# Attention with score and stack products on parts of TensorE's rows, two heads or pairs side by side

### What does this kernel compute?

```python
q = feature_map(x @ Wq.T); k = feature_map(x @ Wk.T); v = x @ Wv.T   # (b, t, 16, 16) each
q = q * D ** (-0.5)
attn = einsum('bqhd,bkhd->bhqk', q, k) ** 2
attn = where(tril, attn, 0)
o = einsum('bhqk,bkhd->bqhd', attn, v)
z = attn.sum(-1)
o = o / (z + EPS)
return o.reshape(b, t, 256) @ Wo.T
```

### Which lines change?

A group now has four score steps, one per block of keys. Each runs four products, two heads by two pairs: a head uses 64 of the 128 rows, its 64 rows of the key stack and of the query stack, and each head has a bank of its own; two sets of two banks take turns. The query stack has no zeros any more (256 columns per pair instead of 512), and VectorE copies it in one instruction on 128 rows. A stack product takes only the 32 rows of its pair; the two pairs of a group are issued alternately, into two banks. ScalarE does two squares per step, and GpSimd one mask of 512 elements per diagonal step. Three banks are shared in turn instead of four; the result of `V` moves to a score bank. The step order has two `R` per group, a `P` after every score step, `O` after step 2, and the third transposition `C` of the start stands between the two `R`.

```diff
@@ -684,10 +684,8 @@
 W3 = KH * 4 * HID
-SCORES = [(0, PRE), (1, PRE), (None, NT - 1)] + [(i, j) for j in range(PRE) for i in range(PAIRS3)]
-
-P_ORDER = [*range(PRE, NT), *range(PRE)]
-NS = len(SCORES)
+KEYS = [*range(PRE, NT), *range(PRE)]
+NS = len(KEYS)
 LAST_AT = (NT - 1) * 2 * OWN
 AT = LAST_AT + 2 * P
@@ -785,13 +783,13 @@
     with ExitStack() as ctx:
         c = Core(nc, ctx, "attn1")
         bank = [c.ps(f"bank{i}", [P, 512]) for i in range(8)]
-        qk_bank, score_bank, pv_bank = bank[4:8], bank[4:7], bank[7]
+        qk_bank, score_bank, pv_bank = bank[4:8], (bank[3:5], bank[5:7]), bank[7]
         own = range(PRE, NT)
         Q_ORDER = [*own, *range(PRE)]
-        P_AT, T_AT, O_AT = (2, 3, 4, 5), 1, 5
+        T_AT, O_AT = 1, 2
         def steps():
             yield "X", 0, 0
@@ -804,19 +802,16 @@
             yield "C", 1, 0
             yield "D", 1, 0
             yield "R", 0, 0
+            yield "C", 2, 0
             yield "R", 0, 1
-
-            yield "C", 2, 0
-            yield "R", 0, 2
-            yield "R", 0, 3
             yield "D", 2, 0
             for n in range(NG):
                 for i in range(NS):
                     yield "S", n, i
-                    if i < 4 and n + 1 < NG:
+                    if i < 2 and n + 1 < NG:
                         yield "R", n + 1, i
-                    if n and i in P_AT:
-                        yield "P", n - 1, P_AT.index(i)
+                    if n:
+                        yield "P", n - 1, i
                     if n >= 2 and i == T_AT:
                         yield "T", n - 2, 0
                     if n == NG - 1 and i == O_AT:
@@ -843,7 +838,7 @@
         qn = c.sb("qn", [P, NT, 2 * HID])
         vp = c.over("vp", vp_at, [P, NT, H3, 32])
         c_hi, c_lo = c.sb("c_hi", [P, 3, TOK], F32R), c.sb("c_lo", [P, 3, TOK], F32R)
-        stack_q = c.sb("stack_q", [P, 2, PAIRS3, 2, OWN], F32R)
+        stack_q = c.sb("stack_q", [P, 2, PAIRS3, OWN], F32R)
         stack_k = c.sb("stack_k", [P, 2, PAIRS3, TOK], F32R)
         at = c.sb("at", [P, 2, PAIRS3, AT])
         pvs = c.sb("pvs", [P, OWN])
@@ -887,22 +882,23 @@
                 "X": [(("x", k), prep.s_lo, k + 1) for k in range(KH)],
                 "W": [(("v", n), s_vp, n + 1)],
                 "C": [(("c", n), s_clo, n + 1)],
-                "R": [(("r", n, part), s_stack["qk"[part >= 2]], (2 * n + part % 2 + 1) * (1 if part >= 2 else 2))],
+                "R": [(("r", n, part, i), s_stack["qk"[part % 2]], PAIRS3 * n + i + 1) for i in range(PAIRS3)],
                 "T": [(("t", n), s_o, n + 1)],
                 "O": [(("o", n), s_olo, n + 1)],
-                "V": [(("w", t), addn.s_sum, t + 1) for t in range(NO)] * (n == 0),
             }.get(what, []):
                 released[key] = sem, count
                 order.append(key)
         place = {key: i for i, key in enumerate(order)}
         def shared(*key):
-            return bank[place[key] % 4]
+            return bank[place[key] % 3]
         def claim(pe, *key):
-            if place[key] >= 4:
-                pe.wait_ge(*released[order[place[key] - 4]])
+            if place[key] >= 3:
+                pe.wait_ge(*released[order[place[key] - 3]])
             return shared(*key)
+
+        out_bank = score_bank[0]
         def columns(t):
@@ -911,16 +907,23 @@
         def features(t):
             return slice(0 if t >= PRE else H3, 2 * H3)
-        def at_of(n, i):
-
-            pair, j = SCORES[i]
-            if pair is None:
-                return at[:, n % 2, :, LAST_AT:AT].rearrange("p a (h q) -> p a h q", h=2)
-            return at[:, n % 2, pair, j * 2 * OWN:(j + 1) * 2 * OWN].rearrange("p (h q) -> p h q", h=2)
-
-        def rows_of(slot):
-
-            return slice(slot * P // 2, (slot + 1) * P // 2)
+        def at_of(n, i, h=None):
+
+            j = KEYS[i]
+            size = OWN if j < NT - 1 else P
+            whole = at[:, n % 2, :, j * 2 * OWN:j * 2 * OWN + 2 * size].rearrange("p a (h q) -> p a h q", h=2)
+            return whole if h is None else whole[:, :, h, :]
+
+        def wait_squares(eng, m):
+
+            eng.wait_ge(s_at, 2 * (m + 1))
+
+        def scores_of(n, i, h):
+            size = OWN if KEYS[i] < NT - 1 else P
+            return score_bank[(NS * n + i) % 2][h][:, 0:PAIRS3 * size].rearrange("p (a q) -> p a q", a=PAIRS3)
+
+        def head_rows(h):
+            return slice(h * P // 2, (h + 1) * P // 2)
         @block.sync
         def _(sp):
@@ -953,15 +956,11 @@
                     pool.affine_select(out=m, in_=m, compare_op=ALU.not_equal, fill=1.0, base=0,
                                        pattern=[[-D3, heads], [-1, D3]], channel_multiplier=1).then_inc(s_const, 1)
-            pool.memset(stack_q[:, :, :, :, :].bitcast(F32), 0.0).then_inc(s_const, 1)
             for what, n, part in steps():
-                if what == "S" and SCORES[part][1] >= PRE:
-                    pool.wait_ge(s_at, NS * n + part + 1)
-                    whole = at_of(n, part)
-                    if SCORES[part][0] is None:
-                        diag, mask = whole, tri[:, :].unsqueeze(1).unsqueeze(1).broadcast_to([P, PAIRS3, 2, P])
-                    else:
-                        diag, mask = whole[:, :, 0:P], tri[:, :].unsqueeze(1).broadcast_to([P, 2, P])
+                if what == "S" and KEYS[part] >= PRE:
+                    wait_squares(pool, NS * n + part)
+                    diag = at_of(n, part)[:, :, :, 0:P]
+                    mask = tri[:, :].unsqueeze(1).unsqueeze(1).broadcast_to([P, PAIRS3, 2, P])
                     pool.tensor_tensor(diag, diag, mask, ALU.mult).then_inc(s_mask, 1)
             for i, (e, cols) in enumerate(AHEAD_PIECES[:ON_POOL]):
@@ -1002,26 +1001,13 @@
                 if what == "D":
                     act.wait_ge(s_cf, n + 1)
                     act.activation(c_hi[:, n, :], shared("c", n)[:, :], ACT.Copy).then_inc(s_chi, 1)
-                if what == "R" and part < 2:
-                    act.wait_ge(s_rf, 4 * n + part + 1)
-                    if n == 0 and part == 0:
-                        act.wait_ge(s_const, 20)
-                    if n >= 2:
-                        act.wait_ge(s_sc, NS * (n - 1))
-                    for slot in range(2):
-                        act.activation(stack_q[rows_of(slot), n % 2, part, slot, :],
-                                       shared("r", n, part)[rows_of(slot), 0:OWN], ACT.Copy)\
-                           .then_inc(s_stack["q"], 1)
                 if what == "S":
                     if n >= 2:
                         act.wait_ge(s_pv, n - 1)
-                    m = NS * n + part
-                    act.wait_ge(s_sc, m + 1)
-                    out = at_of(n, part)
-                    src = score_bank[m % 3][:, :]
-                    src = src.rearrange("p (a h q) -> p a h q", a=2, h=2) if SCORES[part][0] is None else \
-                        src.rearrange("p (h q) -> p h q", h=2)
-                    act.activation(out, src, ACT.Square, scale=D3 ** -0.5).then_inc(s_at, 1)
+                    act.wait_ge(s_sc, NS * n + part + 1)
+                    for h in range(2):
+                        act.activation(at_of(n, part, h), scores_of(n, part, h), ACT.Square, scale=D3 ** -0.5)\
+                           .then_inc(s_at, 1)
                 if what == "P" and n == NG - 1 and part == NT - 1:
                     for e, cols in AHEAD_PIECES:
@@ -1071,12 +1057,16 @@
                 if what == "D":
                     dve.wait_ge(s_chi, n + 1)
                     dve.tensor_tensor(c_lo[:, n, :], shared("c", n)[:, :], c_hi[:, n, :], ALU.subtract).then_inc(s_clo, 1)
-                if what == "R" and part >= 2:
-                    dve.wait_ge(s_rf, 4 * n + part + 1)
+                if what == "R":
                     if n >= 2:
                         dve.wait_ge(s_sc, NS * (n - 1))
-                    dve.tensor_copy(stack_k[:, n % 2, part - 2, :], shared("r", n, part)[:, :])\
-                       .then_inc(s_stack["k"], 1)
+                    dve.wait_ge(s_rf, 2 * n + part + 1)
+                    for i in range(PAIRS3):
+                        src = shared("r", n, part, i)
+                        if part:
+                            dve.tensor_copy(stack_k[:, n % 2, i, :], src[:, :]).then_inc(s_stack["k"], 1)
+                        else:
+                            dve.tensor_copy(stack_q[:, n % 2, i, :], src[:, 0:OWN]).then_inc(s_stack["q"], 1)
                 if what == "P" and part == NT - 1:
                     dve.wait_ge(s_pv, n + 1)
                     if n:
...
@@ -1159,54 +1149,49 @@
                 if what == "R":
                     if n == 0 and part == 0:
                         pe.wait_ge(s_const, 19)
-                    out = claim(pe, "r", n, part)
-                    pair = 2 * n + part % 2
-                    chunk, first = pair // 4, 2 * (pair % 4)
-                    pe.wait_ge(s_clo, 1 if part < 2 else chunk + 2)
```

(71 more changed lines are left out.)

### Where does the old version spend its time?

One profiled execution on the slowest core, in us unless ns is written; L12 is line 12 of the kernel. 1 busy time (PEld: TensorE's weight loads), 2 busy tenths in 40 slices (PEclk: granted clock), 3 DMA queues, 4 the chain that ended last, 5 costly groups with the idle time before them and its releaser, 6 DMA issues.

```text
span 252.5 us, 4336 instructions; the slowest of 8 cores (250.4 to 252.5 us)
## 1 busy us (share of the span) xinstructions
PE 229.7 (91%) x1535; PEld 190.0 (75%) x1535; DVE 169.4 (67%) x362; ACT 155.8 (62%) x307; POOL 135.0 (53%) x172
## 2 busy tenths in 40 slices
PE   7799999997899896889898899989999799999992
PEld 7688878896476665568677654568999699999991
DVE  3786483878678999859556334384547967776785
ACT  6557876526547877783347988847487084567440
POOL 5126573556309776657870444585573445875502
PEclk9999999999999999979999999999999999999999
DMA  5997000000000000002997000000005354260001
GB/s 130 333 354 250 4 1 3 0 3 0 2 3 0 1 0 0 1 3 75 292 319 314 0 0 3 1 3 0 1 3 189 103 211 156 93 252 3 0 1 42
DMA packets 3333, 19.88 MB, mean 79 GB/s; under 512 B 1008, under 2 KB 1264, under 8 KB 2032
## 3 DMA queue, kind: packets, MB, share of 16 engines
q1 hardware_dynamic: 3312, 19.61, 23.1%
HBM read 19.34 MB, written 0.26 MB: 78 GB/s over the span
## 4 chain that ended last, share of the span: by engine, by line
PE 57%; DVE 19%; ACT 9%; POOL 6%; issue 4%; DMA 3%; POOLq 1%; SPq 0%; ACTq 0%; DVEq 0%
PE ffn_bank L83 7%; PE ffn_bank L85 6%; PE ffn_bank L84 6%; PE attn_bank L83 5%; PE ffn_bank L96 4%; PE attn_bank L85 4%; PE attn_bank L84 4%; PE attn_bank L1213 3%; PE attn_bank L1195 3%; DMA attn_staged<-w 3%; POOL all_w_lo L324 2%; DVE ffn_square_up L1498 2%; POOL ffn_h_lo L1373 2%; PE attn_bank L96 2%; DVE ffn_pair L508 2%
## 5 line engine op out<-in xcount | busy, mean ns | idle before, releaser
L85 PE MATMUL ffn_bank<-ffn_xT_hi,all_w_lo 128*128 128x256 f32 (+2 forms) x136 | 39.5, 290 | 0.0
L324 POOL TENSOR_TENSOR all_w_lo<-all_w,third_w_hi 128x512 fp32r<-128x512 f32 x16 | 22.4, 1433 | 14.9 <-ACT third_w_hi L320 14.9
L324 POOL TENSOR_TENSOR all_w_lo<-all_w,ffn_w_hi 128x512 fp32r<-128x512 f32 x16 | 22.0, 1406 | 13.3 <-ACT ffn_w_hi L320 13.3
L459 ACT ACTIVATE ffn_h_hi<-ffn_h 128x512 fp32r<-128x512 f32 x15 | 9.5, 632 | 27.3 <-DVE ffn_h L553 27.3
L85 PEld LDWEIGHTS ffn_bank<-ffn_xT_hi,all_w_lo 128*128 128x128 f32 (+1 forms) x136 | 25.4, 187 | 0.5
L1373 POOL TENSOR_TENSOR ffn_h_lo<-ffn_h,ffn_h_hi 128x512 fp32r<-128x512 f32 x14 | 18.9, 1351 | 8.0 <-ACT ffn_h_hi L1429 7.9
L965 POOL TENSOR_TENSOR attn_at<-attn_at,attn_tri 128x256 f32<-128x256 f32 (+1 forms) x12 | 10.9, 914 | 17.4 <-ACT attn_at L1024 17.4
L83 PE MATMUL ffn_bank<-ffn_xT_hi,ffn_w_hi 128*128 128x256 f32 x64 | 18.3, 286 | 2.0 <-DVE ffn_h L553 2.0
L83 PE MATMUL ffn_bank<-ffn_xT_hi,third_w_hi 128*128 128x256 f32 x64 | 18.3, 286 | 0.4 <-POOL all_w_lo L324 0.4
L84 PE MATMUL ffn_bank<-ffn_xT_lo,third_w_hi 128*128 128x256 f32 x64 | 18.1, 283 | 0.0
L556 DVE TENSOR_TENSOR ffn_h_lo<-ffn_h,ffn_h_hi 128x512 fp32r<-128x512 f32 x15 | 11.0, 737 | 10.5 <-ACT ffn_h_hi L459 10.5
(11 more groups left out here) (387 smaller groups left out, 766.9 us busy)
## 6 DMA issues: line engine op xcount, KB each, us to landing
all_w<-w SPq DMA_DIRECT2D x8, 1536.0 KB, 8.7
all_w<-w SPq DMA_DIRECT2D x1, 3216.0 KB, 19.1
attn_staged<-w SPq DMA_DIRECT2D x3, 512.0 KB, 9.0
all_w<-w SPq DMA_DIRECT2D x1, 1024.0 KB, 20.7
all_x<-x SPq DMA_DIRECT2D x2, 256.0 KB, 3.7
attn_staged<-w SPq DMA_DIRECT2D x1, 280.0 KB, 6.8
out<-all_x SPq DMA_DIRECT2D x2, 128.0 KB, 1.8
all_carry<-carry SPq DMA_DIRECT2D x1, 0.5 KB, 10.5
```

Source lines behind the costliest of these rows:

```text
L85: return pe.matmul(out, w_lo, x_hi, start=False, stop=stop, skip_group_check=True)
L324: return eng.tensor_tensor(self.lo[:, at, cols], self.staged[:, at, cols], self.hi[e % len(self.hi)][:, cols], ALU.subtract)
```

### How fast was the old version?

| what | value |
|---|---|
| time, median of 3 runs | 253.75 us (253.68 to 254.32) |
| profiled execution, its own time | 254.22 us |
| span of its slowest core | 252.5 us |
| granted clock of TensorE, by core | 0.981 to 1.000 |
| granted clock of the slowest core, 136 to 166 us | 1.00 |
| busy of that core over the span | PE 229.7 us, DVE 169.4, ACT 155.8, POOL 135.0 |
| busy from 145.5 to 151.5 us | PE 6.00 of 6.00 us, ACT 5.16, POOL 2.80, DVE 2.26 |
| busy from 139.0 to 145.5 us | PE 5.86 of 6.50 us, ACT 6.03, POOL 3.20, DVE 2.26 |

### What did the forecast say?

TensorE was taken to bound the attention, 6.10 us per four-head group, ScalarE second. Two full groups -2.0, first group -1.3 and +0.5, last group -0.5 and +0.4: -2.9 us, giving 250.8 us, range 248.8 to 253.3.

### What happened to the run time?

New time over old: 1.0389, so slower.

| | before | after |
|---|---|---|
| time, median of the runs on one chip | 254.03 us | 264.47 us |
| ratio | | 1.0389 (95% interval 1.0322 to 1.0455) |
| profiled execution: time, span of the slowest core | 254.22, 252.5 us | 264.44, 262.6 us |
| spans by core | 250.4 to 252.5 us | 253.4 to 262.6 us |
| mean granted clock by core | 0.981 to 1.000 | 0.923 to 0.955 |

One of the four executions after took 277.46 us, with a mean clock of 0.80 to 0.83 on all cores of one die, and is left out of the ratio.

What follows compares the result with a forecast made beforehand.

Steps and rivals of the forecast that it cites:

- TensorE's products keep the price that rows at full clock showed: TensorE's attention products, priced from the trace before: 0.23 us per 512 columns, 0.43 us for one after a change of kind.
- slow case: Products on part of the rows neither overlap nor hide weight loads; eight more per group at 0.20 us, about 259 us; slower 0.10.
- Products on parts of the rows overlap; a full group saves 1.0 us.: Score and stack products of a full group of four heads run side by side on TensorE's rows, saving 1.0 us per group.
- The first group, paced by ScalarE, saves 1.3 us.: In the attention's first group ScalarE loses four query stack copies and gains one square, -1.3 us.
- The first scores come 0.5 us later.: The first group's scores wait until VectorE has copied both query stacks and both key stacks (0.69 us each), +0.5 us.
- The last group's turn waits 0.4 us longer for its copy.: In the last group the turn follows closer on the copy it waits for, +0.4 us.
- The next stage moves along.: The stage after the attention and its weight splits shift with the attention's saving of 2.9 us.

### Why was the prediction wrong?

**The main cause.** The change took TensorE's clock away. With score products on 64 of 128 rows and stack products on 32, every core's granted clock fell from 1.00 to 0.50 (of the two levels, from 2.4 to 1.2 GHz) as the attention's stacks and scores began, and stayed there for 13.5 to 34 us while the engine was recorded busy for most of it, in many windows 2.00 of 2.00 us. On the slowest core the stretch from the first score product to the last products with V grew by 9.9 us (8.4 us up to the last 32 products with V, 1.5 us in those), nearly the whole 10.4 us by which the median time grew; on five other cores, low for 24 us, it grew by 5.6 us up to the last 32. Even the products with V, which the change leaves alone, went from 0.57 to 1.01 us for eight.

**What ties it to the rows.** With the same order, waits, columns and number of products, but all of them on 128 rows, the clock held in four of eight cores and was back after 3.5 us in the others. With the same columns on 64 and 32 rows, one product after another on the same rows, it was low for 44 to 48 us in every core and the kernel took 276.4 us. Those two kernels also differ in the values, in how weight loads hide, and in that only the second changes between products of different row counts; this last point is not separated by a run. Values don't explain it all: with the stacks alone back on 128 rows the kernel computes what the changed one does, and the clock was low for mostly 10 us instead of mostly 24 (258.3 us). With the scores alone back on 128 rows it was low for 13 to 17 us (262.6 us, part of it from a clock of 0.81 on two cores in the next layer). So either half of the change was enough for a fall. The idle 1.47 us ahead of the first scores seems to have helped to start it: six cores fell in it, and with full rows four cores fell within 2.1 us after it, where the kernel before, with a wait of 0.41 us, lost the clock in none. But it wasn't the cause: filled with full products, the clock still fell in every core, and the kernel took 260.9 us.

The Trainium skill ("TensorE: Matmul & The Clock Gate", Part 1: The HAM clock gate) says that a clock gate lets the engine run at full or at half rate by how busy it has been. The trace agrees on the two rates in the attention, 1.00 and 0.50; but the busy time that a profile records is no measure of that, since the clock stayed at 0.50 with 2.00 of 2.00 us recorded as busy.

**Step by step.**

- *TensorE's products keep the price that rows at full clock showed.* This is the step that failed. The prediction priced every product at a clock of 1.00 and had no term for a clock that the change itself moves, neither in the sum nor in the rivals. Its slow case named about 259 us for products that neither overlap nor hide their weight loads; the time came out on that side, 5 us further, by another mechanism.
- *Products on parts of the rows overlap; a full group saves 1.0 us.* The mechanism was right, and the size was close. In a stretch at full clock, on one core of the kernel with the idle stretch filled, a full group took 5.20 us instead of 6.10, so 0.9 us less. A score step cost 0.43 us against 0.67 with the same products on 128 rows, a key stack step 0.66 against 0.98. The Trainium skill ("TensorEngine Tiling (Array Packing)", Key Properties) says that different tiles can load and multiply in parallel; these numbers agree.
- *The first group, paced by ScalarE, saves 1.3 us.* Mis-sized. By the prices that the prediction itself gave, four copies at 0.38 us less one square at 0.50, it would have been 1.0. At full clock, on a core of the kernel with the idle stretch filled, the first group took 4.06 us instead of 4.80, so 0.7 us less; TensorE waits 1.04 us there for ScalarE's squares.
- *The first scores come 0.5 us later.* Mis-sized. From the end of VectorE's second low part to the first score product it was 1.72 us before (137.12 to 138.84) and 3.00 us after (136.44 to 139.44), so 1.3 us: a transposition now stands ahead of the key stack product, and both key stacks (1.30 us) stand ahead of the first scores. On the mean of the cores the first score product starts 1.4 us later.
- *The last group's turn waits 0.4 us longer for its copy.* About right: TensorE waits 0.51 us for that copy at full clock (0.55 us in the changed kernel's slowest core).
- *The next stage moves along.* Right: the difference is made up within the attention, and afterwards the clock of the slowest core is back.

**What stays open.** By what rule the clock goes isn't settled. Without added work, every kernel here with products on few rows lost it in all eight cores; but 32 added products on 64 rows held a full clock in six of eight cores, so it isn't the rows of each product alone. Two cores of that run had lost their clock before the added products; one was back after 3.5 us, the other after 51, and what set them apart isn't shown. Nor is it whether the changes between row counts have a part in it. Nor is it shown why the low stretch of the changed kernel lasts 13.5 us in two cores and 34 in one. What the change would be worth with the clock kept at no cost wasn't measured as a time. An estimate from the stretches at full clock: 4.1 us for the first group, 4.8 for the second (the third without its turn of 0.37), 5.2 for the third and 5.6 from there to the last 32 products with V (156.36 to 162.00 on one core), together 19.7 us instead of 22.6. With 1.3 us lost ahead of the first scores that leaves about 1.5 us, not the 2.9 predicted.

### What carries over to other kernels?

Before packing small products side by side on TensorE's rows, ask what they do to its granted clock: read the clock by stage and core in the trace, not the busy share, and set half-rate stretches into the sum as a case of their own. A change that saves 0.9 us of 6.1 per full group at full clock made the slowest core 9.9 us longer here, because the unchanged work beside it ran at half rate too. Added work can hold the clock, but must be paid: 32 added products on 64 rows kept it in six of eight cores, and another execution, with a mean clock of 0.98 or more on every core, took 258.5 us, still above the 254 us of before.

### What did the hardware show that was not expected?

- A busy TensorE at half clock: 0.50 granted for 34 us on the slowest core, from 146 to 168 us with 2.00 of every 2.00 us recorded busy, until after the last products with V.
- In this kernel the fall is easy and the return hard: with the products on few rows one after another the clock stayed low for 44 to 48 us, with the same columns on 128 rows it was back within 3.5 us.
- Each core falls and returns at its own moment (falls from 137.3 to 140.5 us, returns from 151.8 to 174.5 us in the changed kernel), so that the slowest core, not the typical one, sets the time: spans of 253.4 to 262.6 us in one execution.
